# DLRM tower on one core: first transfers staged, last layer in column groups, product tiles laid out by halves, five folds by adding DMAs

## The chip, the cores and the metric

One core of a Trainium2 chip runs the program: TensorE (PE, with its weight loads as PEld), VectorE (DVE), ScalarE (ACT), GpSimd (POOL) and SyncE (SP), each with its own instruction stream; they meet at semaphores only. The metric is the device time of one execution in microseconds (us); lower is better.

## The reference

Thirty-two embedding tables are looked up for 1024 samples. Each of the 496 pairs of fields has a 64x64 matrix; the pair's score is a bilinear form. The scores and 16 dense features go through three dense layers. All is float32.

```python
e = jnp.stack([tbl_0[ids[:, 0]], ..., tbl_31[ids[:, 31]]], axis=1)      # 1024 x 32 x 64
p = inputs[:, ids_x, :]          # the pairs (i, j), i < j
q = inputs[:, ids_y, :]
pw = jnp.einsum('bpi,pij->bpj', p, w)
out = jnp.einsum('bpj,bpj->bp', pw, q)
h = jnp.concatenate([z, dense_ctx], axis=1)
h = jnp.maximum(h @ W_top1 + b_top1, 0.0)
h = jnp.maximum(h @ W_top2 + b_top2, 0.0)
y = h @ W_top3
```

## The kernel before

**Stages and steps.** The batch is cut into five stages of 128, 128, 256, 256 and 256 columns (L37). Each stage runs the same 31 steps. A step (s, k) has four duos: eight matmuls of weights by the embedded rows `xs` into `pbuf` (L608, PE), of 64 rows each, two at a time. Each f32 matmul shows as two instructions, so a step is 16. DVE multiplies `pbuf` by the partner rows (`quarters`, `special` or `xs`) into eight tiles of `prod` (L506, L520) and raises `drained`. Later PE sums the tiles over partitions with matmuls by a window of ones into `zacc` (L639), four column groups side by side, in two rounds of four matmuls (16 instructions). Of most steps (all but 6, 22 and 30) the eight tiles are pairs of halves that may be added first: a fold. Then PE needs one round, 8 instructions.

**Who folds.** `FOLDS_AT` lists the folds of DVE, {after step: (steps,)}, 11 in stage 1, 7 in stage 2, 20 in stage 3 and one, step 12, in stage 4. Each is two instructions of half the tiles (L529). `POOL_FOLDED` lists 25 steps of stage 4 that GpSimd folds, one instruction each (L376), behind all its gathers. What is in neither list is summed in two rounds, as (2, 20), (3, 20) and (4, 19).

**Order on PE.** `SUMS_AT` says after which step of the stage which sums are run; (7, 3), (10, 8), (13, 12), (16, 15) in stage 4 mean: after step 7 the sums of steps 0 to 2, after 10 those of 3 to 7, and so on. A sum waits for `drained` and for `folded` or `pool_folded` (L614 to L619). `pbuf` has three buffers, so PE can be three units ahead of DVE (L601).

**Rows.** `BUNDLES` says at which step the embedded rows of a bundle of couples are transposed (L590) and copied to `xs` and `quarters` by ScalarE (L398, L436). GpSimd gathers them, 252 indirect DMAs of 128 rows (L369), in the order of the bundles, as fast as it can issue them, with a ring of 27 chunks. Bundle 2 is looked up by one-hot matmuls instead (L581), from four tables that ScalarE's queue loads (L386), and one-hots that DVE makes (L479). The gathers of bundles (4, 2), (4, 4) and so on belong to stage 4 but are issued in stage 3.

**Start.** SyncE issues the first ids, the identity, weights 0, `numbers`, the ids for the one-hots, the two windows, the rest of the ids, and weights 1 to 7 (L327 to L342). Before the transposes of bundles 0, 2, 4 and 5 PE runs 4, 4, 4 and 2 products of the identity (L566, `CLOCK_KEPT`), which wait for identity and windows (L564).

**End.** The dense layers of the first 512 samples run within stage 3 (`MLP_AT`), those of the last 512 behind stage 4. The last layer is two matmuls of 1 row by 512 columns (L658), ScalarE copies 1x512 (L454) and SyncE stores it (L350).

Of the kernel before, what the change touches and what calls it, by code (L numbers as in the profile page):

```python
# [7 lines left out]
P = 128  # L8
COLS = 512
# [14 lines left out]
W_FIRST = 3  # L24
# [49 lines left out]
LAST = len(STAGES) - 1  # L74
DENSE_LOADED_AT, MLP_LOADED_AT = 10, 66
# [63 lines left out]
def place(s, duo, n):  # L139

    unit, part = divmod(duo, parts(s))
    return (2 * unit + n) * parts(s) + part

# [72 lines left out]
def folds_before(s, k):  # L216
    return 2 * (sum(len(FOLDED[t]) for t in range(s)) + sum(n < k for n in FOLDED[s]))


def build(nc, out, ids, tables, wtiles, wtop1, btop1, wtop2, btop2, wtop3, dense_rows, eye, ones, ones4,  # L220
# [5 lines left out]
    with ctx:  # L226
# [23 lines left out]
        wt3 = sb("wt3", [P, H2 // P])  # L250
# [19 lines left out]
        pbuf = ps("pbuf", [P, 2 * PS_BUFS, COLS])  # L270
        zacc = ps("zacc", [P, COLS])
# [5 lines left out]
        consts_loaded = sem("consts_loaded")  # L277
# [14 lines left out]
        pool_folded = sem("pool_folded")  # L292
        summed = sem("summed")
# [15 lines left out]
        def ys(h):  # L309

            return h1s[0:1, h, :]
# [8 lines left out]
        def _(sp):  # L320
# [7 lines left out]
            sp.dma_start(ident[:], eye).then_inc(consts_loaded, 16)  # L328
# [19 lines left out]
            for h in range(HALVES):  # L348
                sp.wait_ge(relu_done, MLP_GROUPS * (h + 1))
                sp.dma_start(out[:, h * COLS:(h + 1) * COLS], ys(h)).then_inc(y_stored, 16)  # L350
# [3 lines left out]
        def _(pool):  # L354
            pool.wait_ge(first_ids_loaded, 16)
            for b, (_, s, first, couples) in enumerate(ALL_BUNDLES):
                if (s, first) == (1, 0):
                    pool.wait_ge(ids_loaded, 16)
                if looked_up(b):
                    continue  # L360
                for j in range(first, first + couples):
# [11 lines left out]
            for k in POOL_FOLDED:  # L373
                pool.wait_ge(drained, units_before(LAST, k + 1))
                both = products_at(LAST, k, 0, 2 * QUAD).rearrange("p (t h c) -> p t h c", h=2, c=STAGES[LAST][1])
                nc.gpsimd.tensor_tensor(both[:, :, 0, :], both[:, :, 0, :], both[:, :, 1, :], ALU.add  # L376
                                        ).then_inc(pool_folded, 1)

        @block.scalar
        def _(act):  # L380
            for c, j in enumerate(LOOKED_UP):
                if c == 0:

                    act.wait_ge(first_ids_loaded, 16)
                for f in range(2):
# [58 lines left out]
            def finish_group(h, n, bank):  # L444
# [8 lines left out]
                else:  # L453
                    done = nc.scalar.activation(ys(h), bank[0:1, :], ACT.Copy)  # L454
# [19 lines left out]
        def _(dve):  # L474
# [11 lines left out]
            def multiply_unit(s, k, u):  # L486
# [6 lines left out]
                if kind == "fold":  # L493
# [4 lines left out]
                    if n == 1:  # L498
                        to, of = to.rearrange("p (t c) -> p t c", c=cols), buffer(number)[:, :, 0:cols]
# [37 lines left out]

            dve.wait_ge(numbers_loaded, 16)
# [13 lines left out]
        def _(pe):  # L552
# [9 lines left out]
            def keep_clock(bank, matmuls):  # L562

                pe.wait_ge(consts_loaded, 3 * 16)  # L564
# [233 lines left out]
```

## Time and profile before

| | us |
|---|---|
| median of 3 runs (428.17 to 428.96) | 428.72 |
| the profiled execution | 429.1 |
| its span in the profile | 427.2 |
| PE, DVE, ACT, POOL busy | 404.8, 336.9, 184.3, 305.7 |
| mean granted clock of TensorE | 0.992 |

The chain of work that ended last is 78% PE, 7% ACT, 6% DVE. A row of the timeline gives the start, the duration, the engine, the line, what is written and read, and how many instructions were merged (x12); a bracket tells how long the engine stood idle before it and what released it. SPq and ACTq are issues of DMAs by SyncE and ScalarE. "issue" is time for which the profile shows no cause.

### The profile page before, as it was taken

What the parts mean: (1) busy time and instruction counts of PE and PEld (TensorE: products, weight loads), DVE (VectorE), ACT (ScalarE), POOL (GpSimd) and SP (SyncE); (2) the same over time, 40 slices, a digit from 0 to 9 for tenths busy, and PEclk for the clock granted to TensorE, in tenths of its full rate; (3) what the DMA queues carried; (4) which work ended last, traced back from release to release, by engine and by line L of the source; (5) the groups of instructions that cost most, each with busy time, mean ns of one, the idle gap of its engine ahead of it and who ended that gap; (6) DMA issues with size and microseconds to landing.
All of it is one profiled execution on the core that took longest, in us unless ns stands there. A gap on an engine that the chain in (4) does not pass through costs nothing.

```text
span 427.2 us, 11522 instructions
## 1 busy us (share of the span) xinstructions
PE 404.8 (95%) x4770; PEld 294.6 (69%) x4770; DVE 336.9 (79%) x371; ACT 184.3 (43%) x506; POOL 305.7 (72%) x281
## 2 busy tenths in 40 slices
PE   0889998999999999999999999999999998999997
PEld 0779998898887677677765656557657676667542
DVE  0349778589988889999998899857999989899400
ACT  1287566391655465225761146405648361000021
POOL 5877777777777777777777777777778965859400
PEclk9999999999999999999999999999999999999999
DMA  6847767476747444544343344333443432320000
GB/s 159 246 126 214 233 181 225 123 229 199 197 132 259 139 102 127 146 121 110 106 125 97 82 117 122 104 75 81 123 120 97 120 81 93 100 75 2 2 0 0
DMA packets 32830, 53.29 MB, mean 125 GB/s; under 512 B 7638, under 2 KB 7894, under 8 KB 32652
## 3 DMA queue, kind: packets, MB, share of 16 engines
q1 hardware_dynamic: 24196, 43.27, 33.0%
q0 software_dynamic: 8064, 8.27, 9.9%
q10 hardware_dynamic: 520, 1.02, 0.8%
q8 instruction: 38, 0.62, 0.6%
q14 instruction: 12, 0.10, 0.1%
HBM read 52.54 MB, written 0.00 MB: 123 GB/s over the span
## 4 chain that ended last, share of the span: by engine, by line
PE 78%; ACT 7%; DVE 6%; issue 5%; DMA 2%; POOL 1%; DVEq 0%
PE pbuf L608 45%; PE zacc L639 17%; ACT quarters L436 4%; PE tps L590 4%; DVE prod L506 4%; PE pbuf L646 3%; PE tps L646 3%; DVE prod L529 2%; DMA rows<-tbl_d,idx 2%; PE tps L652 2%; PE pbuf L652 2%; ACT xs L398 1%; PE tps L658 1%; PE tps L581 1%; POOL rows L369 1%
## 5 line engine op out<-in xcount | busy, mean ns | idle before, releaser
L369 POOL DMA_INDIRECT rows<-tbl_d,idx x252 | 246.6, 979 | 78.8 <-issue 75.9
L506 DVE TENSOR_TENSOR prod<-pbuf,quarters 128x1024 f32<-128x1024 f32 x224 | 259.3, 1216 | 46.2 <-PE pbuf L608 32.0
L608 PE MATMUL pbuf<-xs,weights 64*128 64x256 f32 (+1 forms) x2480 | 246.0, 347 | 5.1 <-DVE prod L506 4.0
L608 PEld LDWEIGHTS pbuf<-xs,weights 64*128 64x128 f32 x2480 | 199.5, 190 | 48.7 <-issue 28.7
L639 PE MATMUL zacc<-prod,window 128*32 128x256 f32 (+1 forms) x1968 | 92.2, 333 | 2.1 <-ACT zs L442 1.8
L436 ACT ACTIVATE quarters<-tps 32x256 f32<-32x256 f32 (+1 forms) x256 | 86.2, 337 | 2.7
L639 PEld LDWEIGHTS zacc<-prod,window 128*32 128x32 f32 x1968 | 55.4, 110 | 33.4 <-issue 7.9
L376 POOL TENSOR_TENSOR prod<-prod 128x1024 f32<-128x1024 f32 x25 | 58.8, 2382 | 15.3 <-DVE prod L506 15.2
L398 ACT ACTIVATE xs<-tps 128x512 f32<-128x512 f32 (+1 forms) x33 | 18.7, 566 | 89.1 <-PE tps L590 88.3
L529 DVE TENSOR_TENSOR prod<-prod 128x512 f32<-128x512 f32 (+1 forms) x78 | 45.8, 637 | 0.1
L442 ACT ACTIVATE zs<-zacc 128x256 f32<-128x256 f32 (+1 forms) x15 | 5.1, 342 | 80.9 <-PE zacc L639 80.8
L520 DVE TENSOR_TENSOR prod<-pbuf,special 128x512 f32<-128x512 f32 (+1 forms) x40 | 21.7, 574 | 0.3 <-PE pbuf L608 0.3
L590 PE MATMUL tps<-ident,rows 128*128 128x128 f32 x120 | 20.5, 292 | 0.5 <-DMA rows<-tbl_d,idx 0.5
L590 PEld LDWEIGHTS tps<-ident,rows 128*128 128x128 f32 x120 | 12.9, 143 | 9.7 <-issue 9.0
L566 PE MATMUL tps<-ident 128*128 128x128 f32 x24 | 4.8, 364 | 11.6 <-DMA window<-window_d 11.6
L646 PE MATMUL tps<-zs,wt 128*128 128x512 f32 x32 | 14.8, 604 | 0.0
L646 PE MATMUL pbuf<-zs,wt 128*128 128x512 f32 x32 | 14.2, 598 | 0.0
L520 DVE TENSOR_TENSOR prod<-pbuf,xs 128x512 f32<-128x512 f32 (+1 forms) x20 | 11.5, 574 | 1.5 <-PE pbuf L608 1.5
L479 DVE TENSOR_TENSOR prod<-wt,numbers 125x1024 f32<-125x1024 int32 x4 | 4.6, 1221 | 9.8 <-DMA wt<-small_ids_d 9.8
L566 PEld LDWEIGHTS tps<-ident 128*128 128x128 f32 x24 | 4.3, 266 | 11.7 <-issue 11.6
L535 DVE TENSOR_TENSOR zs<-zacc,dense 128x256 f32<-128x256 f32 (+1 forms) x5 | 1.8, 366 | 12.4 <-PE zacc L639 12.4
L646 PEld LDWEIGHTS pbuf<-zs,wt 128*128 128x128 f32 x32 | 5.9, 190 | 7.4 <-issue 7.4
(33 smaller groups left out, 119.3 us busy)
## 6 DMA issues: line engine op xcount, KB each, us to landing
weights<-wtiles_d SPq DMA_DIRECT2D x155, 256.0 KB
rows<-tbl_d,idx POOLq DMA_INDIRECT x252, 2.8
wt<-wtop_d SPq DMA_DIRECT2D x1, 1024.0 KB
zs<-tbl_d ACTq DMA_DIRECT2D x4, 250.0 KB
dense<-dense_d SPq DMA_DIRECT2D x1, 512.0 KB, 4.5
wt<-wtop_d SPq DMA_DIRECT2D x1, 512.0 KB
wt<-small_ids_d SPq DMA_DIRECT2D x1, 256.0 KB, 7.1
idx<-ids_d SPq DMA_DIRECT2D x1, 112.0 KB, 8.5
```

Source lines behind the costliest of these rows:

```text
L369: pool.indirect_dma_start(rows[:, c % ROWS_RING, f * EMBED:(f + 1) * EMBED], None, tables[2 * j + f], bass.IndirectOffsetOnAxis(ap=idx[:, ...
L376: nc.gpsimd.tensor_tensor(both[:, :, 0, :], both[:, :, 0, :], both[:, :, 1, :], ALU.add).then_inc(pool_folded, 1)
L398: nc.scalar.activation(xs[:, slot:slot + couples, 0:cols], of, ACT.Copy).then_inc(x_ready, 1)
L436: done = nc.scalar.activation(quarters[PART * n:PART * (n + 1), number % Q_RING, part, 0:cols], of[at:at + PART, n // 2 * cols:(n // 2 + 1 ...
L506: done = nc.vector.tensor_tensor(to, of, q, ALU.mult)
L520: done = nc.vector.tensor_tensor(to[:, :, h, :], of, q, ALU.mult)
L529: nc.vector.tensor_tensor(both[:, :, 0, :], both[:, :, 0, :], both[:, :, 1, :], ALU.add).then_inc(folded, 1)
L590: done = nc.tensor.transpose(tps[:, c * P:(c + 1) * P], rows[:, (start + c) % ROWS_RING, :], ident[:])
L608: done = nc.tensor.matmul(to[:, n, :], weights[a:a + EMBED, b % W_RING, duo * P:(duo + 1) * P], xs[a:a + EMBED, x_slot(s, i // 2), 0:cols] ...
L639: done = nc.tensor.matmul(zacc[32 * g:32 * (g + 1), 0:cols], ones_at, products_at(s, k, at, 1), start=(n == 0 and part == 0), stop=((n == ...
L646: done = nc.tensor.matmul(bank, wt1[:, kb, m * P:(m + 1) * P], zs[:, kb, h * COLS:(h + 1) * COLS], start=(kb == 0), stop=(kb == BLOCKS - 1))
L652: done = nc.tensor.matmul(bank, wt2[:, kb, m * P:(m + 1) * P], h1s[:, kb, :], start=(kb == 0), stop=(kb == H1 // P - 1))
```

## The change

1. Staging. SyncE waits for the second pair of tables before it issues weights 2 to 4 (`W_FIRST` is 5), and for the gathers of bundle 1 before the rest of the ids, the windows and the further weights. ScalarE waits for the gathers of bundle 0 before it issues the second pair of tables. The windows and the identity have semaphores of their own; the windows are awaited at the first sum.
2. Clock keeping multiplies zeros that DVE writes at the start, so it waits for no transfer: 24 products ahead of bundle 0, 4 ahead of bundle 1, none later.
3. `prod` is laid out by halves: the tiles to be added lie 4 tiles apart, so a fold is one contiguous add of half the step's columns, on DVE (one instruction instead of two) and on GpSimd. `fold_place` finds the tile for the sum.
4. Five folds by adding DMAs from SBUF to SBUF, issued by GpSimd: (2, 20) ahead of the gathers of bundle (3, 4), (3, 10) ahead of (4, 2), (3, 20) ahead of (4, 8), (3, 25) ahead of (4, 12), (4, 19) ahead of its own fold of step 18. GpSimd waits for the step's products first. (3, 10) and (3, 25) were folds of DVE, the others were unfolded. (4, 12) goes from DVE to GpSimd.
5. The last layer runs in four column groups of 128 columns with 32 weight columns, of which one is not zero; ScalarE copies 128x128, and the output is stored as 4 rows of 128 per half.

```diff
-W_FIRST = 3
+W_FIRST = 5
...
-    {1: (0,), 4: (3, 4), 6: (5,), 7: (7,), 8: (8,), 11: (9, 10, 11), 14: (13,), 18: (14, 15), 20: (18,), 21: (19,),
-     25: (24,), 26: (25,), 27: (26,), 28: (27,), 30: (28, 29)},
-    {13: (12,)},
+    {1: (0,), 4: (3, 4), 6: (5,), 7: (7,), 8: (8,), 11: (9, 11), 14: (13,), 18: (14, 15), 20: (18,), 21: (19,),
+     25: (24,), 27: (26,), 28: (27,), 30: (28, 29)},
+    {},
...
-    0, 1, 2, 3, 4, 5, 7, 8, 10, 11, 13, 14, 15, 16, 17, 18, 20, 21, 23, 24, 25, 26, 27, 28, 29
+    0, 1, 2, 3, 4, 5, 7, 8, 10, 11, 12, 13, 14, 15, 16, 17, 18, 20, 21, 23, 24, 25, 26, 27, 28, 29
...
+ADDED_AT = {
+    (3, 4): ((2, 20),), (4, 2): ((3, 10),), (4, 8): ((3, 20),), (4, 12): ((3, 25),), 18: ((4, 19),),
+}
...
-CLOCK_KEPT = (4, 0, 4, 0, 4, 2)
+
+ADDED_AT = {
+    (3, 4): ((2, 20),), (4, 2): ((3, 10),), (4, 8): ((3, 20),), (4, 12): ((3, 25),), 18: ((4, 19),),
+}
+
+CLOCK_KEPT = (24, 4, 0, 0, 0, 0)
...
+def fold_place(s, duo, n):
+
+    unit, part = divmod(duo, parts(s))
+    return QUAD * (duo % 2) + parts(s) * unit + n * parts(s) // 2 + part // 2
...
-            sp.dma_start(window[:], ones).then_inc(consts_loaded, 16)
-            sp.dma_start(window4[:], ones4).then_inc(consts_loaded, 16)
+            load_weights(1)
+
+            sp.wait_ge(tables_loaded[1], 16 * 2)
+            for b in range(2, W_FIRST):
+                load_weights(b)
+            sp.wait_ge(gathered[1], 16 * 4)
             sp.dma_start(idx[:, 2 * COUPLES:], ids[:, 2 * COUPLES:]).then_inc(ids_loaded, 16)
-            for b in range(1, W_FIRST):
-                load_weights(b)
+            sp.dma_start(window[:], ones).then_inc(windows_loaded, 16)
+            sp.dma_start(window4[:], ones4).then_inc(windows_loaded, 16)
             for s in range(len(STAGES)):
...
+            def add_by_dma(place):
+
+                for s, k in ADDED_AT.get(place, ()):
+                    pool.wait_ge(drained, units_before(s, k + 1))
+                    number = ADDED.index((s, k))
+                    pool.dma_start(products_at(s, k, 0, QUAD), products_at(s, k, QUAD, QUAD), accum_op=ALU.add
+                                   ).then_inc(added[number % ADDS], 16)
...
+                add_by_dma((s, first))
...
+                add_by_dma(k)
                 pool.wait_ge(drained, units_before(LAST, k + 1))
-                both = products_at(LAST, k, 0, 2 * QUAD).rearrange("p (t h c) -> p t h c", h=2, c=STAGES[LAST][1])
-                nc.gpsimd.tensor_tensor(both[:, :, 0, :], both[:, :, 0, :], both[:, :, 1, :], ALU.add
-                                        ).then_inc(pool_folded, 1)
+                first = products_at(LAST, k, 0, QUAD)
+                nc.gpsimd.tensor_tensor(first, first, products_at(LAST, k, QUAD, QUAD), ALU.add).then_inc(pool_folded, 1)
...
+                else:
+                    act.wait_ge(gathered[0], 16 * 4)
...
-                    done = nc.scalar.activation(ys(h), bank[0:1, :], ACT.Copy)
+                    done = nc.scalar.activation(ys(h), bank[:, 0:P], ACT.Copy)
...
-                        to = to.rearrange("p (t h c) -> p t h c", h=2, c=cols)
+                        to = products_at(s, k, 0, 2 * QUAD).rearrange("p (h t c) -> p t h c", h=2, c=cols)
+                        to = to[:, n * u:n * (u + 1), :, :]
...
-                cols = STAGES[s][1]
-                for f in range(2):
-                    both = products_at(s, k, QUAD * f, QUAD).rearrange("p (t h c) -> p t h c", h=2, c=cols)
-                    nc.vector.tensor_tensor(both[:, :, 0, :], both[:, :, 0, :], both[:, :, 1, :], ALU.add
-                                            ).then_inc(folded, 1)
+                first = products_at(s, k, 0, QUAD)
+                nc.vector.tensor_tensor(first, first, products_at(s, k, QUAD, QUAD), ALU.add).then_inc(folded, 1)
...
+            nc.vector.memset(zeros, 0.0).then_inc(zeroed, 1)
...
-                pe.wait_ge(consts_loaded, 3 * 16)
+                pe.wait_ge(zeroed, 1)
                 for n in range(matmuls):
-                    nc.tensor.matmul(bank[:, 0:P], ident[:], ident[:], start=True, stop=True)
+                    nc.tensor.matmul(bank[:, 0:P], zeros, zeros, start=True, stop=True)
...
+                    pe.wait_ge(windows_loaded, 2 * 16)
...
+                by_dma = (s, k) in ADDED
+                if by_dma:
+                    number = ADDED.index((s, k))
+                    pe.wait_ge(added[number % ADDS], 16 * (number // ADDS + 1))
...
-                rounds = 1 if k in FOLDED[s] or by_pool else 2
+                rounds = 1 if k in FOLDED[s] or by_pool or by_dma else 2
...
-                            at = place(s, g // 2 * 2 + part, g % 2)
+                            at = fold_place(s, g // 2 * 2 + part, g % 2)
...
-                    done = nc.tensor.matmul(bank[0:1, :], wt3[:, kb:kb + 1], h2s[:, kb, :],
-                                            start=(kb == 0), stop=(kb == H2 // P - 1))
+                    for g in range(QUAD):
+                        done = nc.tensor.matmul(bank[32 * g:32 * (g + 1), 0:P], wt3[:, kb, :],
+                                                h2s[:, kb, g * P:(g + 1) * P],
+                                                start=(kb == 0), stop=(kb == H2 // P - 1))
```

The other lines of the diff give the new semaphores, the layout of `wt3` on the host, `out` as 8 rows of 128, and `folds_before`, which counts one instruction per fold instead of two.

## Rows read from the trace of the kernel before

**Rows 1.** The page, part 1: busy time, share of the span, instructions.

```profile
PE 404.8 (95%) x4770; PEld 294.6 (69%) x4770; DVE 336.9 (79%) x371; ACT 184.3 (43%) x506; POOL 305.7 (72%) x281
```

**Rows 2.** Timeline, first 27 us: start us, us, engine, line, operation, count, [idle <-releaser].

```profile
2.46 1.68 ACTq L386 DMA_DIRECT2D zs<-tbl_d  x4
4.17 1.28 ACT L398 ACT_TABLE_LOAD   x1 [4.17 <-issue]
...
11.59 2.04 PE L566 MATMUL tps<-ident 128*128 128x128 f32 x8 [11.59 <-DMA window<-window_d]
12.15 1.97 POOL L369 DMA_INDIRECT rows<-tbl_d,idx  x1 [0.30 <-issue]
...
15.41 3.79 PE L608 MATMUL pbuf<-xs,weights 64*128 64x128 f32 x32 [0.56 <-ACT xs L398]
...
24.64 2.06 PE L608 MATMUL pbuf<-xs,weights 64*128 64x128 f32 x32
```

**Rows 3.** Timelines of DVE and POOL, 81 to 319 us: three stretched gathers, their folds.

```profile
81.87 0.75 DVE L529 TENSOR_TENSOR prod<-prod 128x256 f32<-128x256 f32 x2
81.96 1.15 POOL L369 DMA_INDIRECT rows<-tbl_d,idx  x1 [0.30 <-issue]
...
192.31 1.28 DVE L529 TENSOR_TENSOR prod<-prod 128x512 f32<-128x512 f32 x2
192.61 1.20 POOL L369 DMA_INDIRECT rows<-tbl_d,idx  x1 [0.30 <-issue]
...
317.51 2.49 DVE L529 TENSOR_TENSOR prod<-prod 128x512 f32<-128x512 f32 x4
318.47 1.15 POOL L369 DMA_INDIRECT rows<-tbl_d,idx  x1 [0.30 <-issue]
```

**Rows 4.** Timelines of POOL and PE, 325 to 347 us: first folds, first sums.

```profile
325.96 18.64 POOL L376 TENSOR_TENSOR prod<-prod 128x1024 f32<-128x1024 f32 x8
...
336.22 1.50 PE L639 MATMUL zacc<-prod,window 128*32 128x256 f32 x24
...
343.82 2.80 PE L639 MATMUL zacc<-prod,window 128*32 128x256 f32 x48
```

**Rows 5.** Groups by line and form, DVE: count | busy us, mean ns | idle before.

```profile
L529 DVE TENSOR_TENSOR prod<-prod 128x512 f32<-128x512 f32 x56 | 37.8, 723 | 0.1
...
L529 DVE TENSOR_TENSOR prod<-prod 128x256 f32<-128x256 f32 x22 | 8.1, 418 | 0.0
```

**Rows 6.** The page, part 6: DMA issues, size, median us to landing.

```profile
rows<-tbl_d,idx POOLq DMA_INDIRECT x252, 2.8
...
dense<-dense_d SPq DMA_DIRECT2D x1, 512.0 KB, 4.5
```

**Rows 7.** The chain that ended last, in order of time, first 32 us.

```profile
6.61 7.43 DMA rows<-tbl_d,idx
...
29.51 1.61 PE tps L566 x8
```

**Rows 8.** Timelines of POOL and PE, 253 to 263 us: around (3, 10).

```profile
253.35 0.95 POOL L369 DMA_INDIRECT rows<-tbl_d,idx  x1 [0.30 <-issue]
...
261.46 1.50 PE L639 MATMUL zacc<-prod,window 128*32 128x256 f32 x24
```

**Rows 9.** Timelines of DVE and PE, 354 to 376 us.

```profile
354.78 3.44 DVE L529 TENSOR_TENSOR prod<-prod 128x512 f32<-128x512 f32 x2
...
359.41 4.70 PE L608 MATMUL pbuf<-xs,weights 64*128 64x256 f32 x24 [1.53 <-DVE prod L506]
...
371.98 4.02 PE L608 MATMUL pbuf<-xs,weights 64*128 64x256 f32 x32
```

**Rows 10.** The chain that ended last: a stretch of sums, and the end.

```profile
45.33 3.75 PE zacc L639 x128
...
423.09 1.89 PE tps L658 x4
...
425.01 0.59 ACT h1s L454
```

More of the change, by code:

```diff
@@ L67 @@
 POOL_FOLDED = (
-    0, 1, 2, 3, 4, 5, 7, 8, 10, 11, 13, 14, 15, 16, 17, 18, 20, 21, 23, 24, 25, 26, 27, 28, 29
+    0, 1, 2, 3, 4, 5, 7, 8, 10, 11, 12, 13, 14, 15, 16, 17, 18, 20, 21, 23, 24, 25, 26, 27, 28, 29
 )
-CLOCK_KEPT = (4, 0, 4, 0, 4, 2)
+ADDED_AT = {
+    (3, 4): ((2, 20),), (4, 2): ((3, 10),), (4, 8): ((3, 20),), (4, 12): ((3, 25),), 18: ((4, 19),),
+}
+CLOCK_KEPT = (24, 4, 0, 0, 0, 0)
 MLP_STAGE, MLP_AT = 3, (5, 7, 13, 19, 20, 22, 30)
 LAST = len(STAGES) - 1
+ADDED = [step for of in ADDED_AT.values() for step in of]
+ADDS = 10
 DENSE_LOADED_AT, MLP_LOADED_AT = 10, 66
@@ L216, in folds_before @@
 def folds_before(s, k):
-    return 2 * (sum(len(FOLDED[t]) for t in range(s)) + sum(n < k for n in FOLDED[s]))
+    return sum(len(FOLDED[t]) for t in range(s)) + sum(n < k for n in FOLDED[s])
 def build(nc, out, ids, tables, wtiles, wtop1, btop1, wtop2, btop2, wtop3, dense_rows, eye, ones, ones4,
@@ L249, in build @@
         wt2 = sb("wt2", [P, H1 // P, H2])
-        wt3 = sb("wt3", [P, H2 // P])
+        wt3 = sb("wt3", [P, H2 // P, 32])
         b1 = sb("b1", [P, H1 // P])
@@ L270, in build @@
         pbuf = ps("pbuf", [P, 2 * PS_BUFS, COLS])
+        zeros = h2s[:, 0, 0:P]
         zacc = ps("zacc", [P, COLS])
@@ L276, in build @@
         dense_loaded = sem("dense_loaded")
-        consts_loaded = sem("consts_loaded")
+        ident_loaded = sem("ident_loaded")
+        windows_loaded = sem("windows_loaded")
+        zeroed = sem("zeroed")
         mlp_loaded = sem("mlp_loaded")
@@ L292, in build @@
         pool_folded = sem("pool_folded")
+        added = [sem(f"added{n}") for n in range(ADDS)]
         summed = sem("summed")
@@ L309, in ys @@
         def ys(h):
-            return h1s[0:1, h, :]
+            return h1s[:, h, 0:P]
         def bank_of(b):
@@ L349, in _ @@
                 sp.wait_ge(relu_done, MLP_GROUPS * (h + 1))
-                sp.dma_start(out[:, h * COLS:(h + 1) * COLS], ys(h)).then_inc(y_stored, 16)
+                sp.dma_start(out[QUAD * h:QUAD * (h + 1), :], ys(h)[0:P:32, :]).then_inc(y_stored, 16)
             sp.wait_ge(y_stored, 16 * HALVES)
@@ L498, in multiply_unit @@
                     if n == 1:
-                        to, of = to.rearrange("p (t c) -> p t c", c=cols), buffer(number)[:, :, 0:cols]
+                        to = products_at(s, k, fold_place(s, u, 0), 2).rearrange("p (t c) -> p t c", c=cols)
+                        of = buffer(number)[:, :, 0:cols]
                         q = quarters[:, at, part:part + 1, 0:cols].to_broadcast([P, 2, cols])
                     else:
-                        to = to.rearrange("p (t h c) -> p t h c", h=2, c=cols)
+                        to = products_at(s, k, 0, 2 * QUAD).rearrange("p (h t c) -> p t h c", h=2, c=cols)
+                        to = to[:, n * u:n * (u + 1), :, :]
                         of = buffer(number).rearrange("p b c -> p (b c)").rearrange("p (t h c) -> p t h c", h=2, c=cols)
@@ L586, in transpose_bundle @@
                 start, chunks = first_chunk(s, first), couples * STAGES[s][1] // P
-                pe.wait_ge(consts_loaded, 3 * 16)
+                pe.wait_ge(ident_loaded, 16)
                 pe.wait_ge(gathered[b], 16 * 2 * chunks)
@@ L759 @@
         dense_rows[free[n]] = dense[:, n]
+    wt3 = np.zeros((P, H2 // P, 32), np.float32)
+    wt3[:, :, 0] = np.asarray(inputs["W_top3"]).reshape(H2 // P, P).T
     window = np.zeros((P, 62), np.float32)
@@ L778 @@
         "btop2_d": np.asarray(inputs["b_top2"]).reshape(H2 // P, P).T,
-        "wtop3_d": np.asarray(inputs["W_top3"]).reshape(H2 // P, P).T,
+        "wtop3_d": wt3,
         "dense_d": dense_rows,
@@ L791 @@
           for k, v in arrays.items()}
-    out = nc.dram_tensor("y_d", (1, BATCH), mb.dt.float32, kind="ExternalOutput").ap()
+    out = nc.dram_tensor("y_d", (CHUNKS, P), mb.dt.float32, kind="ExternalOutput").ap()
     build(nc, out, ap["ids_d"], [ap[f"tbl_{f}_d"] for f in ORDER], ap["wtiles_d"], ap["wtop1_d"],
```

2 lines of the change are left out of this document (1 added, 1 removed).

## The prediction

> **What bounds the kernel now.** I read the page's busy times first: PE is busy 95% of the span, DVE 79%, GpSimd (POOL) 72% [rows 1]. So TensorE is the first suspect everywhere, and the chain of waits agrees. But the averages hide three stretches, and the change works in all three. The start: up to 14 us PE has done eight clock-keeping instructions and waits for gathered rows [rows 2]. The middle, 45 to 311 us: PE hardly waits, and GpSimd issues one gather every 1.25 us (0.95 busy, 0.30 between) without rest until 325.87 us [rows 3]. The last stage: GpSimd then turns to its 25 folds of 2.33 us each [rows 4]. The page's 72% for GpSimd is therefore misleading: it has no free time before 325.87, and whatever is put into its stream moves all that follows. The number to look for is its slack, how long ahead of PE's use each fold ends.
>
> **GpSimd's slack in the last stage.** The eight folds of steps 0 to 5, 7 and 8 take 18.64 us from 325.96, so step 2's ends at 332.95 and step 7's, the seventh, at 342.3 [rows 4]. PE's sums of steps 0 to 2 start at 336.22, of which step 2's at 337.1 (0.43 us for 8 instructions); those of 3 to 7 start at 343.82, step 7's at 346.0 (8, 8, 8 and 16 instructions lie ahead of it) [rows 4]. Slack: 4.1 us at step 2, 3.7 at step 7. If GpSimd is later by L and PE is early, PE stands at step 7 and comes out of it L - 3.7 later than now.
>
> **What makes GpSimd earlier or later.** (1) Four adding DMAs are issued inside the gather stream (the fifth comes among the folds). No direct DMA of GpSimd is in the trace. Its nearest row is the gather, 1.25 us with its gap; ScalarE's issue of a direct one, 1.68 for four, is the low end [rows 2], and a gather that was held to 1.97 [rows 2] the high end, 2.3 with its gap. I take the gather, the same queue: +5.0 us, between 1.7 and 9.2. (2) Staging: gathers 7 and 8 took 1.47 and 1.97 us instead of 0.95 [rows 2] while the transfers ran at full share; with half of the weights and tables held back I expect 0.95: -1.5 (0 at worst). (3) The layout. [rows 3] are three stretched gathers, each with the fold of DVE in which it started. A fold is two instructions, each 0.61 us (0.34 in the narrow stages). The gather of 192.61 took 0.25 us more than 0.95 and was free at 192.9, where the *first* of DVE's two ends; that of 81.96 took 0.20 more, free at 82.2, again the end of the first; that of 318.47 0.20 more, free at 318.7, the end of the second of four. So a gather must get past DVE once, at its very start, and waits for the end of the one instruction that runs. After the start there are 22 stretched gathers (those of 81.96 and 318.47 are the first and the last), together 6.6 us beyond the period. The change makes one instruction of the two. If folds fall at random on a period of 1.25 us, an instruction of length t costs t*t/2.5 on average: now 54 of 0.61 (56 [rows 5] less the two of (4, 12), which come when the gathers are done) and 22 of 0.34 us give 8.0 + 1.0 = 9.0, seen 6.6, a factor 0.73. After: 25 folds (27 less the two that go to DMAs) of about 1.17 and 11 of about 0.62 give 13.7 + 1.7 = 15.4, times 0.73 is 11.3. So +4.7 us, with the luck of the phases from +2.5 to +7; zero if longer holds are not worse.
>
> The Trainium skill has this rule ("SBUF — State Buffer", section "Who interferes with whom"): a DVE instruction with two SBUF inputs contends with a GpSimd instruction that reads SBUF, and the later one blocks for the whole instruction. The trace agrees, with waits of 0.20 to 0.25 us in the three rows; by that rule one long instruction blocks longer than two short ones, and it speaks against this layout. The same page holds that DMAs never contend with a compute engine; by that alone, the layout would cost nothing and GpSimd would be 4.7 us less late, which is the first rival.
>
> L = 5.0 - 1.5 + 4.7 = 8.2 us. The layout makes nothing else slower or faster that counts: GpSimd's fold stays at 1024 elements, DVE's loses one start of some 0.07 us, and the multiply writes the same runs.
>
> **PE's own path up to there.** At the start the fourth gather is issued at 6.61 and lands 7.43 later, against a median of 2.8 [rows 6, 7]. Held-back tables and weights should bring it from 14.04 to some 11 (bounds 9.4 and 14.0). But ScalarE now waits for it before it issues the second pair of tables, 0.42 us each, and its table load of 1.28 us came behind the issues [rows 2]: it is ready 2.1 us after the landing, where it took 0.84 before. Steps 0 and 1 start 1.7 us earlier. They ran 3.79 us for 32 instructions where the same cost 2.06 at 24.64 [rows 2], half clock (1.2 GHz) whatever the mean clock says. Of the 24 clock-keeping products (48 instructions) the trace has only the price at half clock, 2.04 us for 8 [rows 2]: at that they take 12 us, at full clock 6. So they may hold PE a little past the landing, or leave it idle before it; I count half of the 1.7. Of the 28 clock-keeping instructions now, 20 come at the bundles after the first; the eight at 29.51 alone stand in the chain with 1.61 us [rows 7]. Eight are new at bundle 1, about 1. Together about 3 us at the first sums (bounds 0.5 and 5). SyncE stands in its queue until gather 8; weights 5 and up and the other ids wait behind it, and are due past 30 and at 38 us: nothing.
>
> In stages 2 and 3 PE saves 0.43 us each in the sums of (2, 20) and (3, 20), 1.3 in the last layer, and what it now stalls behind the two folds that leave DVE, at most their 1.28 us each. What guards this path is (3, 10): its add is issued before the gather of 253.35, by then 3 us late, at about 256; 512 KB were 4.5 us on their way once [rows 6], an add that reads both sides 4.5 to 9, so it lands between 261 and 265. PE asks at 261.9 [rows 8] less its gain. So PE waits for it, and stands about where it is today. None of this counts at the end as long as PE reaches the sum of step 7 ahead of GpSimd, and there it has 4.5 us of lateness in hand.
>
> **From step 7 on.** PE is L - 3.7 = 4.5 us late. DVE's fold of (4, 12) took 3.44 us beside GpSimd's fold [rows 9] instead of 1.28; PE stood 1.53 us for it and took 4.70 us for the 24 instructions after it that need 2.8. It goes to GpSimd: -3.4. GpSimd then works through without a pause: fold 14, its thirteenth, ends at 334.2 + 30.3 = 364.5, and PE, today at 364.9, wants it at 366; from there GpSimd gains on PE. Smaller stalls at 371.98 (32 instructions in 4.02 us; 3.7 is the rule) [rows 9] and later: -0.4. The second round of (4, 19): -0.4. Its add is issued at about 372 and wanted at 384.
>
> The end: the last layer was 4 instructions, 1.88 us, and ScalarE's copy of 1x512 0.59 [rows 10]. Four column groups of 128 columns work side by side, as the sums do: 128 of these took 3.75 us [rows 10], 16 take 0.47 and the drain. 0.6 for 1.9, and the copy of 128x128 0.28: -1.6. The output's transfer stays.
>
> Sum: +4.5 - 3.4 - 0.4 - 0.4 - 1.6 = -1.3 us. The profiled execution was 429.1 us around a span of 427.2, 0.4 above the median of 428.72. So 427.4 us by the median.
>
> **Rivals.**
> *Holds don't add up* (layout costs nothing): L = 3.5, PE leaves step 7 0.2 us early, the rest as above: -6.0, 422.7 us. For it: no instruction of 1.2 us that reads two products is in the trace. Against it: three ends that agree to 0.05 us.
> *GpSimd later still* (the slower side): one direct DMA on it costs 2.3 us instead of 1.25, or the phases fall badly. Every microsecond of L goes to the end one for one: the change is -9.5 + L, slower from L = 10.4. With 4 x 2.3, L = 12.4: +2.9, 431.6 us. For it: the stream has no gap to take it up.
> *The adds land late*: one that takes 13 us instead of 6 has PE stand at (3, 10) until 269 and be 7 us late; the gains behind it (1.3 last layer, 0.4, stalls 0.8) leave 4.5 at step 7, just the forecast, so that is where it begins to decide; at 17 us it costs 4 us more, 431.4. For it: nothing like it is in the trace. Against: 512 KB in 4.5 us.
> *The staging doesn't help*: the first gather is no earlier, or the clock falls again. Under the forecast only GpSimd's 1.5 us count: 428.9.
>
> **Chances.** Forecast 0.50 (425.5 to 429.3 by itself), holds don't add up 0.23, GpSimd later 0.16, adds late 0.07, staging 0.04. Measurement tells 0.2%, 0.9 us, from no change. Faster: 0.31 of the forecast and 0.23, 0.54. Slower: 0.02, 0.14, 0.06, 0.01, 0.23. Same: the rest, 0.23. The range takes in both outer cases: 422.2 to 431.8; some 0.18 is left out.
>
> **What would show it.** GpSimd's first fold starts at 334 (forecast), 329.5 (holds don't add up) or 338. Gathers stretched by up to 1.1 us, each ending with a DVE fold. PE waits for GpSimd at the sums of steps 2 and 7, and for a DMA at (3, 10). DVE has no fold after 330. Step 0 starts near 13.7. The adding DMA's issue is 0.95. I am wrong if PE never waits for GpSimd's folds, or if its start is within 5 us of today's and the time still doesn't move.

## The result and the profile after

The changed kernel takes 430.78 us (median of 9 runs, 428.64 to 432.77), the kernel before 428.39 on the same chips: ratio 1.0051, 95% interval 1.0028 to 1.0073. It is half a per cent slower; 427.4, faster, was forecast. The profiled execution took 432.77 us, the longest of the nine, around a span of 430.7, so the steps below, read from one execution, add up to 3.5 us over the span of before and not to the 2.4 of the medians.

The page of the changed kernel, parts 1 and 2 (busy times, and TensorE's granted clock in 40 slices), answers to [rows 1]:

```profile
PE 407.2 (95%) x4798; PEld 299.2 (69%) x4798; DVE 328.9 (76%) x330; ACT 183.4 (43%) x506; POOL 318.1 (74%) x287
...
PEclk9699999999999999999999999999999889999999
```

GpSimd has 12 us more, DVE 8 less. The two eights in the clock line are a stretch of half clock in the last stage, which the rows below show.

DVE's timeline of the changed kernel, three of its folds (start, us, then the instruction):

```profile
153.84 1.21 DVE L563 TENSOR_TENSOR prod<-prod 128x1024 f32<-128x1024 f32 x1
...
214.46 1.22 DVE L563 TENSOR_TENSOR prod<-prod 128x1024 f32<-128x1024 f32 x1
...
289.74 1.21 DVE L563 TENSOR_TENSOR prod<-prod 128x1024 f32<-128x1024 f32 x1
```

And GpSimd's, the gathers that meet them, two adds, and its first fold (to [rows 3, 4]):

```profile
154.00 1.88 POOL L401 DMA_INDIRECT rows<-tbl_d,idx  x1 [0.31 <-issue]
...
214.56 1.93 POOL L401 DMA_INDIRECT rows<-tbl_d,idx  x1 [0.30 <-issue]
...
258.68 1.00 POOL L383 DMA_DIRECT2D prod<-prod  x1
...
289.92 1.85 POOL L401 DMA_INDIRECT rows<-tbl_d,idx  x1 [0.30 <-issue]
291.77 1.00 POOL L383 DMA_DIRECT2D prod<-prod  x1
...
335.71 2.37 POOL L409 TENSOR_TENSOR prod<-prod 128x1024 f32<-128x1024 f32 x1
```

A gather that starts inside a fold of 1.2 us now takes up to 1.99 us instead of 0.95, and ends 0.82 us behind the fold's end, as before. After the start the stretched gathers lose 11.9 us (6.5 before, counted in the same way, as what each takes above 0.947). An add costs GpSimd 1.00 us and no gap of its own: the gather of 289.92 ends at 291.77, where the add starts, and the gap of 0.30 behind it is the one that each gather has in front of it anyway. The first fold starts at 335.71, 9.75 us later than in [rows 4].

PE's timeline of the changed kernel around step (3, 10) and at the sums of steps 0 to 2 of the last stage; the bracket is what it waited for:

```profile
260.29 0.64 PE L678 MATMUL zacc<-prod,window 128*32 128x256 f32 x8
264.15 1.07 PE L678 MATMUL zacc<-prod,window 128*32 128x256 f32 x16 [3.22 <-DMA prod<-prod]
...
338.18 0.64 PE L678 MATMUL zacc<-prod,window 128*32 128x256 f32 x8 [0.83 <-DVE prod L556]
340.53 0.64 PE L678 MATMUL zacc<-prod,window 128*32 128x256 f32 x8 [1.71 <-POOL prod L409]
342.82 1.08 PE L678 MATMUL zacc<-prod,window 128*32 128x256 f32 x8 [1.66 <-POOL prod L409]
343.84 3.78 PE L642 MATMUL pbuf<-xs,weights 64*128 64x256 f32 x16
347.55 0.87 PE L624 MATMUL tps<-ident,rows 128*128 128x128 f32 x4
...
352.00 2.80 PE L678 MATMUL zacc<-prod,window 128*32 128x256 f32 x48
```

At (3, 10) PE waits 3.22 us for the add. Later the sum of step 2 waits until GpSimd's third fold is done, at 342.7, and comes 5.7 us later than before. Then something new: 16 instructions take 3.78 us where 2.0 is the rule, the sum 1.08 instead of 0.64. The stretches of the same execution (start to end, busy times, granted clock, DMA) tell why:

```profile
340.50:342.80 2.30, 0.64 (x8) 0.19 (x9) 0.00 (x0) 0.00 (x0) 2.30 (x2) 0.65 0.00 0
342.80:344.00 1.20, 1.18 (x10) 0.39 (x10) 0.00 (x0) 0.00 (x0) 1.20 (x1) 0.50 0.00 0
344.00:346.00 2.00, 2.00 (x10) 1.64 (x12) 0.04 (x1) 0.00 (x0) 2.00 (x2) 0.50 0.00 0
346.00:348.00 2.00, 2.00 (x10) 1.17 (x9) 1.52 (x2) 0.00 (x0) 2.00 (x2) 0.50 0.00 0
348.00:350.00 2.00, 2.00 (x20) 1.68 (x20) 1.36 (x2) 1.52 (x4) 2.00 (x2) 0.99 0.42 131
```

Having waited three times for GpSimd's folds (0.83, 1.71 and 1.66 us, with 0.64 us of work between), PE is at 1.2 GHz for some six microseconds, from about 341.5 to 348. The sums of 3 to 7 start at 352.00, 8.2 us later than in [rows 4].

The gathers at the start are stretched, too. Beside the seventh and the eighth DVE makes the one-hots, with instructions that read two tiles from SBUF, as a fold does:

```profile
10.52 1.21 DVE L513 TENSOR_TENSOR prod<-wt,numbers 125x1024 f32<-125x1024 int32 x1
12.79 1.21 DVE L513 TENSOR_TENSOR prod<-wt,numbers 125x1024 f32<-125x1024 int32 x1
```

```profile
10.59 1.96 POOL L401 DMA_INDIRECT rows<-tbl_d,idx  x1 [0.30 <-issue]
12.86 1.97 POOL L401 DMA_INDIRECT rows<-tbl_d,idx  x1 [0.30 <-issue]
```

Each gather ends 0.82 us behind the end of the DVE instruction in which it started (12.55 behind 11.73, 14.82 behind 14.00). In the kernel before it is the same (11.84 behind 11.03, 14.12 behind 13.30).

### The profile page after: what moved, and what is told of

Read it like the earlier page. It is cut to its first block, busy times and chain, and to the rows that moved or that the text cites. A ratio compares the mean times of both kernels' runs of the same rounds, so it can differ in the third digit from the quotient of the medians.

```text
span 430.7 us, 11547 instructions
## 1 busy us (share of the span) xinstructions
PE 407.2 (95%) x4798; PEld 299.2 (69%) x4798; DVE 328.9 (76%) x330; ACT 183.4 (43%) x506; POOL 318.1 (74%) x287
## 4 chain that ended last, share of the span: by engine, by line
PE 53%; POOL 27%; issue 9%; ACT 8%; DMA 2%; DVE 1%; ACTq 0%; DVEq 0%; POOLq 0%
PE pbuf L642 32%; POOL rows L401 24%; PE zacc L678 13%; ACT quarters L470 4%; PE pbuf L685 3%; PE tps L624 2%; POOL prod L409 2%; PE pbuf L691 2%; DMA rows<-tbl_d,idx 1%; DVE prod L542 1%; ACT xs L432 1%; POOL prod L383 1%; PE zacc L600 0%; DMA idx<-ids_d 0%; ACT L432 0%
## 5 line engine op out<-in xcount | busy, mean ns | idle before, releaser
L401 POOL DMA_INDIRECT rows<-tbl_d,idx x252 | 252.3, 1001 | 78.9 <-issue 75.6
L409 POOL TENSOR_TENSOR prod<-prod 128x1024 f32<-128x1024 f32 x26 | 61.0, 2409 | 5.0 <-DVE prod L542 4.9
L563 DVE TENSOR_TENSOR prod<-prod 128x1024 f32<-128x1024 f32 (+1 forms) x36 | 37.3, 1053 | 0.1
L484 ACT ACTIVATE h1s<-pbuf,b 128x512 f32<-128x512 f32 x4 | 2.7, 687 | 18.9 <-PE pbuf L685 18.9
L685 PEld LDWEIGHTS tps<-zs,wt 128*128 128x128 f32 x32 | 5.8, 190 | 7.2 <-issue 7.2
```

The source lines that it names most:

```text
L401: pool.indirect_dma_start(rows[:, c % ROWS_RING, f * EMBED:(f + 1) * EMBED], None, tables[2 * j + f], bass.IndirectOffsetOnAxis(ap=idx[:, ...
L409: nc.gpsimd.tensor_tensor(first, first, products_at(LAST, k, QUAD, QUAD), ALU.add).then_inc(pool_folded, 1)
L563: nc.vector.tensor_tensor(first, first, products_at(s, k, QUAD, QUAD), ALU.add).then_inc(folded, 1)
L685: done = nc.tensor.matmul(bank, wt1[:, kb, m * P:(m + 1) * P], zs[:, kb, h * COLS:(h + 1) * COLS], start=(kb == 0), stop=(kb == BLOCKS - 1))
```

## The experiments

Ratios are to the kernel before on the same chip. In the changed kernel the folds, the staging, the adds and the last layer come together; the first two runs undo one suspected cost each.

**DVE's fold in two instructions again.**

```diff
...
-                first = products_at(s, k, 0, QUAD)
-                nc.vector.tensor_tensor(first, first, products_at(s, k, QUAD, QUAD), ALU.add).then_inc(folded, 1)
+                for f in range(2):
+                    first = products_at(s, k, 2 * f, 2)
+                    nc.vector.tensor_tensor(first, first, products_at(s, k, QUAD + 2 * f, 2), ALU.add
+                                            ).then_inc(folded, 1)
```

> The changed kernel, but DVE's fold is again two instructions, each of one half of the (still contiguous) tiles. Theory 1 (long holds): the gathers that DVE's folds stretch lose 11.9 us in the changed kernel and should lose about 6.5 here; GpSimd's first fold starts near 330.5 instead of 335.7, PE waits little or not at all at the sums of steps 0 to 2, its clock does not fall there, and the time is 425 us (between 424 and 427). Rival (the lateness of GpSimd is not what costs): GpSimd starts earlier but the time stays within 1 us of the changed kernel's 430.8. Rival (holds do not depend on the instruction's length): GpSimd's first fold stays at 335 to 336.

424.41 us (423.42 to 425.88), ratio 0.9892 (0.9860 to 0.9924). The stretched gathers lose 5.8 us. Timelines of GpSimd and PE:

```profile
329.84 11.61 POOL L409 TENSOR_TENSOR prod<-prod 128x1024 f32<-128x1024 f32 x5
```

```profile
334.68 0.64 PE L680 MATMUL zacc<-prod,window 128*32 128x256 f32 x8 [0.17 <-POOL prod L409]
336.99 0.64 PE L680 MATMUL zacc<-prod,window 128*32 128x256 f32 x8 [1.67 <-POOL prod L409]
337.56 2.00 PE L644 MATMUL pbuf<-xs,weights 64*128 64x256 f32 x16
```

GpSimd is 5.9 us earlier, the clock holds (16 instructions in 2.00), and the time is 6.4 us below that of the changed kernel, by one more instruction per fold. This alone turns the change from slower into 1.1% faster, and neither rival holds. Theory 1 holds in size and place; one expectation was off, PE still waits 1.7 us once.

**No adds in the gather stream.** (2, 20) and (3, 20) unfolded, (3, 10) and (3, 25) on DVE again.

```diff
-     {1: (0,), 4: (3, 4), 6: (5,), 7: (7,), 8: (8,), 11: (9, 11), 14: (13,), 18: (14, 15), 20: (18,), 21: (19,),
-      25: (24,), 27: (26,), 28: (27,), 30: (28, 29)},
+     {1: (0,), 4: (3, 4), 6: (5,), 7: (7,), 8: (8,), 11: (9, 10, 11), 14: (13,), 18: (14, 15), 20: (18,), 21: (19,),
+      25: (24,), 26: (25,), 27: (26,), 28: (27,), 30: (28, 29)},
...
-    (3, 4): ((2, 20),), (4, 2): ((3, 10),), (4, 8): ((3, 20),), (4, 12): ((3, 25),), 18: ((4, 19),),
+    18: ((4, 19),),
```

> The changed kernel without the four adding DMAs in the gather stream: (2, 20) and (3, 20) are unfolded again, (3, 10) and (3, 25) are folds of DVE again, in one instruction each. The add of (4, 19) stays. Theory (every microsecond put into GpSimd's stream goes to the end): first fold of GpSimd near 331.5 (5.0 earlier for the adds, some 1 later for two more long folds), no wait for a DMA at (3, 10), time near 426 us. Rival (the adds cost by landing late, 3.2 us at step (3, 10), and by traffic): the time falls by less than 1 us, as PE still waits for GpSimd's folds. Rival (adds are cheap, and pay by what they take from PE and DVE): no faster, or slower than 430.8.

428.92 us, ratio 0.9998 (0.9975 to 1.0020). The gathers lose 13.0 us with two folds more, the first fold of GpSimd starts at 331.98, PE waits at the sums (0.26 and 1.67 us) and its clock falls again. Two rows of PE:

```profile
339.13 0.93 PE L678 MATMUL zacc<-prod,window 128*32 128x256 f32 x8 [1.67 <-POOL prod L409]
339.99 3.34 PE L642 MATMUL pbuf<-xs,weights 64*128 64x256 f32 x16
```

So the adds do cost, about 2 us here, but less than the 4.0 they put into the stream. Two reasons are read from the profile and were not tried apart: what they replace on DVE stretches gathers, too, and this version still pays for the clock. It was expected at 426 us, 3 too low. The wait for the DMA at (3, 10) is gone, and PE stands for GpSimd's folds behind it all the same.

**Both.** The two diffs above together.

> Both: DVE's fold in two instructions, and no adding DMA in the gather stream. Theory: GpSimd's first fold starts near 326.5, PE never waits for GpSimd's folds, what the start and the last layer save arrives at the end, 421.5 us (between 420.5 and 424). If only one of the two causes is real, it is no faster than the better of the two kernels that undo one.

423.58 us, ratio 0.9875 (0.9844 to 0.9906). GpSimd's first fold starts at 326.54 and PE waits for none of its folds. It is 0.8 us below the version with the two-instruction fold alone, with intervals that overlap: once the long instruction is gone, the adds cost nothing that can be told. The expected 421.5 was too low by 2 us; the time is inside the range that was given.

**The clock kept at the sums.** The changed kernel, with products of a spare tile into the free bank ahead of the three sums.

```diff
+KEPT_AT = {0: 3, 1: 7, 2: 7}
...
                     for t, n in sums_after(s, k):
+                        if t == LAST and n in KEPT_AT:
+                            bank_is_free(bundles, groups)
+                            keep_clock(tps, KEPT_AT[n])
                         sum_step(t, n)
```

> The changed kernel, but PE runs 3, 7 and 7 clock-keeping products ahead of the sums of steps 0, 1 and 2 of the last stage, where it waits for GpSimd for 0.8, 1.7 and 1.7 us. They fit in the waits. Theory (the wait for GpSimd lets PE's clock fall to 1.2 GHz from 341.8 to 348, which costs 2.4 us on top of the wait): the granted clock stays full there, the time is 2.4 us less, 428.4. Rival (the slow steps come of DVE or of GpSimd's port use, not of the clock): no change, or slower by up to 1 us for the products.

429.05 us (427.17 to 429.65), ratio 0.9998 (0.9979 to 1.0017). PE's timeline:

```profile
337.05 1.83 PE L602 MATMUL tps<-h2s 128*128 128x128 f32 x14
338.84 0.64 PE L680 MATMUL zacc<-prod,window 128*32 128x256 f32 x8
339.41 1.83 PE L602 MATMUL tps<-h2s 128*128 128x128 f32 x14
341.16 0.64 PE L680 MATMUL zacc<-prod,window 128*32 128x256 f32 x8
341.73 2.00 PE L644 MATMUL pbuf<-xs,weights 64*128 64x256 f32 x16
```

The edit only fills PE's waits, and the step behind them takes 2.00 us instead of 3.78. By the ratios it is 2.3 us faster than the changed kernel (1.0051 to 0.9998), the 2.4 expected. The two profiles can't be compared in their ends: GpSimd's first fold starts at 334.00 in this one, 1.7 us earlier, with nothing changed ahead of it. PE's waiting is thus not the whole price of GpSimd's lateness, but about two thirds of it.

**The layout alone on the kernel before.** The layout by halves and the one-instruction fold, nothing else of the change.

```diff
...
-                for f in range(2):
-                    both = products_at(s, k, QUAD * f, QUAD).rearrange("p (t h c) -> p t h c", h=2, c=cols)
-                    nc.vector.tensor_tensor(both[:, :, 0, :], both[:, :, 0, :], both[:, :, 1, :], ALU.add
-                                            ).then_inc(folded, 1)
+                first = products_at(s, k, 0, QUAD)
+                nc.vector.tensor_tensor(first, first, products_at(s, k, QUAD, QUAD), ALU.add).then_inc(folded, 1)
```

> The kernel before with the layout by halves alone: DVE's fold is one instruction, GpSimd's is contiguous, nothing else changes. Theory (long holds): the stretched gathers lose 5 us more than before (about 12 instead of 6.6), GpSimd's first fold starts near 331 instead of 326, PE comes 1 us late out of the sums of steps 0 to 2 of the last stage, DVE's single fold of (4, 12) beside GpSimd still costs its stall: 429.5 us, 0.2% to 0.5% slower than before. Rival (the layout is free by itself and costs only with the adds): 428.4, and the first fold of GpSimd within 1 us of 326.

427.82 us, ratio 0.9985 (0.9967 to 1.0002): no slower, against the theory, though what it rests on happened in the profiled execution: 13.1 us lost by gathers, GpSimd's first fold at 333.00, PE at the sum of step 2 only at 340.1, and its clock down behind it (3.66 us for 16 instructions). What gave most of it back is in the timelines of DVE and GpSimd at (4, 12), which answer to [rows 9]:

```profile
359.48 1.22 DVE L534 TENSOR_TENSOR prod<-prod 128x1024 f32<-128x1024 f32 x1
```

```profile
359.64 3.27 POOL L382 TENSOR_TENSOR prod<-prod 128x1024 f32<-128x1024 f32 x1 [2.42 <-DVE prod L513]
```

Before, DVE's first half ran, GpSimd's fold came between the halves, and the second half waited for it: 3.44 us. Now the one instruction of DVE runs through in 1.22 and GpSimd waits 0.9 for it. The same length that hurts the gathers protects DVE here, and the stretch from the sums of 3 to 7 to those of 12 to 14 is 3.2 us shorter without any fold being moved. PE had come to it 4.7 us late, so this execution, of 430.50 us, is still slower than the profiled one of before (429.1). It is one of the two slowest of its twelve, the two whose mean granted clock is 0.992; the others have 0.996 or more. So this profile explains only in part why the median is no slower. In the change, where (4, 12) goes to GpSimd anyway, this gain is not there to be had a second time.

**The last layer alone**, and **(4, 12) on GpSimd alone**, both on the kernel before.

```diff
-                    done = nc.tensor.matmul(bank[0:1, :], wt3[:, kb:kb + 1], h2s[:, kb, :],
-                                            start=(kb == 0), stop=(kb == H2 // P - 1))
+                    for g in range(QUAD):
+                        done = nc.tensor.matmul(bank[32 * g:32 * (g + 1), 0:P], wt3[:, kb, :],
+                                                h2s[:, kb, g * P:(g + 1) * P],
+                                                start=(kb == 0), stop=(kb == H2 // P - 1))
```

> The kernel before with the last layer in four column groups alone. Theory: 1.2 us less at the end (0.65 us for 1.88), 0.3 less in ScalarE's copy, 0.3 to 0.4 more in the store of four pieces; the one of stage 3 takes another 1.2 off a stretch that PE bounds, and GpSimd's slack of 3.7 us at step 7 covers that. Sum 2.3 us: 426.1. Rival (only the end counts): 427.3.

```diff
-    {13: (12,)},
+    {},
...
-    0, 1, 2, 3, 4, 5, 7, 8, 10, 11, 13, 14, 15, 16, 17, 18, 20, 21, 23, 24, 25, 26, 27, 28, 29
+    0, 1, 2, 3, 4, 5, 7, 8, 10, 11, 12, 13, 14, 15, 16, 17, 18, 20, 21, 23, 24, 25, 26, 27, 28, 29
```

> The kernel before with the fold of (4, 12) on GpSimd instead of DVE, alone. Theory: the fold that took 3.44 us on DVE beside GpSimd is gone, PE's stall of 3.3 to 3.4 us behind it too, GpSimd has room: 425.1. Rival (GpSimd becomes late at the later sums instead): less than 1 us gained, and PE waits for GpSimd behind step 12.

The last layer: 427.33 us, ratio 0.9961 (0.9942 to 0.9980), 1.7 us of the 2.3 expected, between theory (2.3) and rival (1.1), and the interval takes in both. (4, 12): 426.77, ratio 0.9951 (0.9932 to 0.9971), 2.1 us of 3.3. In its profile the stretch from the sums of 3 to 7 to those of 12 to 14 is 3.2 us shorter, as expected (345.78 to 362.76, before 343.82 to 364.04), while it comes to that stretch 2 us later than the profile of before, having changed nothing ahead of it; executions differ that much.

**The start of the kernel before**, in the version without adds and with two-instruction folds, and in the changed kernel: order of transfers, waits and clock keeping as before.

```diff
-W_FIRST = 5
+W_FIRST = 3
...
-CLOCK_KEPT = (24, 4, 0, 0, 0, 0)
+CLOCK_KEPT = (4, 0, 4, 0, 4, 2)
...
-            sp.wait_ge(tables_loaded[1], 16 * 2)
...
-            sp.wait_ge(gathered[1], 16 * 4)
...
-                else:
-                    act.wait_ge(gathered[0], 16 * 4)
```

> The version with DVE's fold in two instructions and without adds in the gather stream, but with the start of the kernel before (order of transfers, windows and identity awaited by the clock keeping, 4, 0, 4, 0, 4, 2 products). Against that version's 423.6 it tells what the staged start brings. Theory: PE reached the first sums 0.6 us earlier with the staged start, so this one is 0.6 us slower, 424.2. Rival (the staged start brings 3 us, lost elsewhere in the changed kernel): 426.5. Rival (it costs, as GpSimd's first gathers came later): 423 or less.

> The changed kernel with the start of the kernel before. Theory (GpSimd decides the last stage, and the staging made its ninth gather 0.7 us later instead of 1.5 us earlier): GpSimd's first fold starts near 335, as in the changed kernel or up to 1 us earlier, the time is 429.5 to 431. Rival (the start's gain on PE reaches the end): 431.5 or more.

425.42 us, ratio 0.9921 (0.9906 to 0.9937), against 0.9875 (0.9844 to 0.9906) with the new start: 2.0 us where PE's path decides, by intervals that just touch, and more than the 0.6 read from one profile. The edit undoes the order of the transfers and the clock keeping together, so which of them brings it is open; the two profiled executions don't show it either, as both come to the sums of 3 to 7 at the same time (344.39 with the new start, 344.48 without). In the changed kernel: 431.83, ratio 1.0077 (1.0055 to 1.0099) against 1.0051 (1.0028 to 1.0073). The intervals overlap; its profile has GpSimd's first fold at 335.43 and the sums of 3 to 7 at 352.07, as the changed kernel's at 335.71 and 352.00. So where GpSimd decides the profiles show nothing left of the new start, while the median is on the side of the rival, 1 us higher. The ninth gather starts at 15.07 with the start of before and at 15.13 with the new one.

**DVE's fold in four instructions.**

```diff
...
-                first = products_at(s, k, 0, QUAD)
-                nc.vector.tensor_tensor(first, first, products_at(s, k, QUAD, QUAD), ALU.add).then_inc(folded, 1)
+                for f in range(4):
+                    first = products_at(s, k, f, 1)
+                    nc.vector.tensor_tensor(first, first, products_at(s, k, QUAD + f, 1), ALU.add
+                                            ).then_inc(folded, 1)
```

> The changed kernel with DVE's fold in four instructions instead of one (the version with two took 424.4 us and lost 5.8 us to stretched gathers, the one with one 11.9). Theory (a gather waits for the end of the running instruction, so the loss goes with its length): the loss is 3 to 4 us, GpSimd's first fold starts near 327.5, and the time is 423.5 to 424.5, as PE hardly waited for GpSimd with two either and DVE pays 0.07 us more for each extra instruction. Rival (two was enough, GpSimd waits for the whole fold otherwise): the loss stays near 6.

426.9 us (424.90 to 430.42), ratio 0.9964 (0.9938 to 0.9989): worse than with two. The profiled execution is one of the slowest, 430.0 us. In it the gathers lose 9.0 us. Most are stretched by 0.08 to 0.28, as the theory has it, but six wait to the end of the last short instruction in the row. The two longest:

```profile
198.52 2.58 POOL L401 DMA_INDIRECT rows<-tbl_d,idx  x1 [0.30 <-issue]
...
317.04 2.91 POOL L401 DMA_INDIRECT rows<-tbl_d,idx  x1 [0.30 <-issue]
```

Here neither theory nor rival holds: a gather does not always get in between two instructions of 0.42 us (0.29 in the narrow stages). Why it does in some folds and not in others is open.

**ScalarE's table load ahead of the wait**, on the version without adds; and **more products ahead of bundle 0** on top.

```diff
+            act.wait_ge(zeroed, 1)
+            nc.scalar.activation(h2s[:, 1, 0:1], zeros[:, 0:1], ACT.Copy)
             for c, j in enumerate(LOOKED_UP):
```

> Two-instruction folds, no adds in the gather stream (423.6 us), and a one-column copy by ScalarE at the very start, so that its table load lies there and not behind the wait for the first gathers. Theory: the first copy to xs starts near 12.7 instead of 13.5 to 13.7, step 0 as much earlier, and PE, which nothing else holds, ends 0.8 us earlier: 422.8. Rival (PE's clock or the gathers of bundle 1 decide, not the table load): no change from 423.6.

```diff
-CLOCK_KEPT = (24, 4, 0, 0, 0, 0)
+CLOCK_KEPT = (34, 4, 0, 0, 0, 0)
```

> As that, with 34 clock-keeping products ahead of bundle 0 instead of 24, so that PE is busy until about 11.5 us and idle for 1 to 2 us only before step 0. Theory (steps 0 and 1 took 3.6 to 3.8 us for 2.06 as the clock fell in the 3 to 4 us of idleness after the 24): they take 2.1 us, bundle 1's rows are ready near 17, and the time is 1 to 2 us below the version with 24: 421 to 422. Rival (bundle 1's rows decide): step 0 is faster, PE waits for rows at bundle 1, less than 0.5 us gained.

With the table load in front: 422.34 us (421.57 to 423.48), ratio 0.9858 (0.9835 to 0.9881), the fastest of all and 0.7 us below the version it is built on by the ratios (0.8 was expected), with overlapping intervals. ScalarE's first rows:

```profile
0.73 1.28 ACT L414 ACT_TABLE_LOAD   x1 [0.73 <-PEq L837]
...
12.16 0.38 ACT L434 ACTIVATE xs<-tps 128x256 f32<-128x256 f32 x1 [9.93 <-PE tps L628]
```

In the changed kernel the same load stood at 12.38 and the copy at 13.68. With 34 products: 423.14, ratio 0.9873 (0.9853 to 0.9894), no gain. PE:

```profile
12.56 2.06 PE L646 MATMUL pbuf<-xs,weights 64*128 64x128 f32 x32 [0.72 <-ACT xs L434]
14.54 1.16 PE L604 MATMUL zacc<-h2s 128*128 128x128 f32 x8
18.12 0.66 PE L628 MATMUL zacc<-ident,rows 128*128 128x128 f32 x2 [2.42 <-DMA rows<-tbl_d,idx]
```

The two steps take 2.06 us as expected, and PE then waits 2.42 for the rows of bundle 1, so the rival holds: those gathers decide the start. They are the fifth to the eighth, and the sixth and the seventh take 1.73 and 1.97 us here, each to 0.82 us behind the end of one of DVE's one-hot instructions.

## Why the prediction was wrong, step by step

**What bounds the kernel** was read rightly: GpSimd's stream decides, its lateness passes to PE at the first sums of the last stage. PE waited for the DMA at (3, 10) where the text said, and for GpSimd at the sums of steps 0, 1 and 2, not at that of step 7.

**The holds** (+4.7): 11.9 less 6.5, +5.4. This step was right, and its trigger is shown, since undoing it alone took 6.4 us off; *holds don't add up* is out. In the kernel before each of the 24 stretched gathers behind the first gather, two at the start and 22 later, ends 0.82 us behind the end of a DVE instruction that reads two tiles from SBUF. The rule of the Trainium skill ("SBUF — State Buffer", "Who interferes with whom"), that of a DVE instruction with two SBUF inputs and a GpSimd instruction that reads SBUF the later one waits for the whole other, agrees with gathers that are stretched by up to 1.04 us and with GpSimd's fold of 3.27; in the folds of four short instructions single gathers of 2.58 and 2.91 us waited past more than one.

**The adds** (+5.0): four times 1.00 us, +4.0, as an add has no gap of its own. What the gathers behind them take more, 0.1 us each, is in the count of the holds. They land in 5.3 to 5.9 us, as far as the trace has it (it lacks the third), inside the 4.5 to 9, so *the adds land late* did not come about.

**The staging on GpSimd** (-1.5): this step failed. The seventh and eighth gathers took 1.96 and 1.97 us, as long as the longest before, and the ninth started at 15.13 instead of 14.42: +0.7. The prediction put their length down to the transfers. The traces put it down to DVE's one-hot instructions, by the same hold as the folds'; this is read from the ends, as no run moved the one-hots. Where the gathers meet them differs between executions: with the start of before the ninth gather starts at 14.38 to 15.07 in four other traces, and with the new one at 14.17 to 15.13, so not even the +0.7 can be put down to the staging. The holds, the adds, this step and some 0.35 us that the other gathers take less make L = 5.4 + 4.0 + 0.7 - 0.35 = 9.75, and not 8.2.

**The place and the clock.** The forecast took the sum of step 7 as the place where PE comes out, L - 3.7 late. PE came out of the sum of step 2, L - 4.1 = 5.7 late, and then lost 2.5 us more to the half clock, which no term held: +8.2 at the sums of 3 to 7 instead of +4.5. That is the failed step that decides the sign: by the prediction's own sum of -9.5 + L, an L of 9.75 gives +0.25 us, no change that could be told, and with products in the waits the ratio is 0.9998. A sign of it stood in the trace of before: behind a wait of 1.66 us at 28.35 the granted clock is 0.50 from 30 to 32 us. But a wait of 1.80 us near 28 us in the changed kernel left it at 1.00, so the fall could be feared and not computed.

**From there on.** -3.4 for (4, 12): -3.4. -0.4 for the second round of (4, 19): -0.4. -0.4 for smaller stalls: +0.3, as the 32 instructions at 376.77 take 4.02 us as in [rows 9], and those at 388.44 and 392.83 take 3.90 and 4.03 where the same took 3.72 and 3.90 before. The end, -1.6: -1.15. The layer took 0.65 for 1.88 and the copy 0.28 for 0.59, but the store in four pieces ends 2.0 us behind the copy instead of 1.6. So 8.2 - 3.4 - 0.4 + 0.3 - 1.15 = +3.55 us, against the 3.5 between the two spans.

**PE's own start** (-3 at the first sums): -0.6 in the profile (44.62 for 45.26), as the two steps stayed at half clock (3.79 us again) and the four products at bundle 1 cost 2.07, not 1. It didn't matter where GpSimd decides, as far as the profiles show; of two versions without GpSimd's lateness the one with the new start is 2.0 us faster.

Of the rivals, *GpSimd later still* has the right direction and came near, but not by its prices: an add cost 1.00 us and not 2.3, L stayed under its limit of 10.4, and the clock made up the rest. Of *the staging doesn't help* the part on GpSimd's 1.5 us came about.

## What to carry to other kernels

An engine whose stream has no free time (here the gathers) is a bound even at 72% busy; cost every instruction put into it, and what other engines' instructions do to it, at its first deadline. Where instructions of two engines hold each other up, as here those of DVE and GpSimd, the length of one instruction is a quantity to tune: two instructions of 0.6 us instead of one of 1.2 were worth 6 us here, four were worse than two, and beside a long operation of the other engine one was better than two. Price a wait of TensorE with the clock: three waits of 0.8 to 1.7 us in a row cost 2.5 us more behind them here. And before you put a long instruction down to memory traffic, look at what another engine ran beside it: the two longest gathers of the start each ended 0.82 us behind one of DVE's one-hot instructions.

## What the runs showed of the hardware

- Gathers (indirect DMAs issued by GpSimd, 0.95 us) are held by DVE instructions with two inputs from SBUF: each of the 24 stretched ones behind the first gather in the kernel before, and of the 23 with the layout alone, ends 0.82 us behind the end of such an instruction. The issue of a direct adding DMA is not held so: at 313.45 it started inside a fold (312.92 to 314.13) and took 0.99 us.
- An adding DMA of 512 KB from SBUF to SBUF took GpSimd 1.00 us to issue and 5.3 to 5.9 us from issue to landing in the changed kernel.
- A DVE fold that started 0.16 us ahead of GpSimd's runs through (1.22 us) when it is one instruction, and takes 3.44 us when it is two [rows 9], as GpSimd gets in between.
- GpSimd waits between short instructions of DVE only sometimes: of 26 stretched gathers beside four-instruction folds six waited to the end of the last one in the row, two of them for 1.6 and 2.0 us, and the others were held for less than 0.3.
- The granted clock fell to 1.2 GHz behind the sums of steps 0 to 2 after waits of 0.83, 1.71 and 1.66 us (the changed kernel), 1.45 and 1.66 (the layout alone), and 0.26 and 1.67 (no adds), and it held after 0.17 and 1.67 (the fold in two instructions), and behind the single wait of 3.22 us at (3, 10) in the changed kernel. Products in the waits kept it up. What makes the difference is open.
